# Sparse feed-forwards by inverted routing: tiles gather their token rows, results go back to token order, and a ring slot reads an expert's weights once

### What is the reference?

```python
x = x + attn_a(layernorm(x))
x = x + ffn(layernorm(x))
x = x + attn_b(layernorm(x))
x = x + ffn(layernorm(x))

def ffn(x):                       # 8 experts, 2 per token, hidden size 512
    scores = sigmoid(x @ gate_W) * route_scale
    topk_scores, topk_idx = top_k(scores, 2)
    topk_w = topk_scores / topk_scores.sum(-1, keepdims=True)
    # for each token: its two experts' outputs, weighted
    y_e = gelu(x @ W1[e] + b1[e]) @ W2[e] + b2[e]
    shared = gelu(x @ Ws1 + bs1) @ Ws2 + bs2
    return sum(topk_w * y_e) + shared
```

### Which lines change?

The ranking is turned round on the chip. Each pair's place is split into a column of 128 and a row in it; VectorE builds one-hot tensors of both, and 32 matmuls sum into PSUM, for each place, which token and which choice stands there. From these come two index tensors. The normalized rows are written to DRAM as they are, in token order (XN), by SyncE. GpSimd gathers each tile's rows from there, 128 at a time, and scatters each 128 rows of results to where the pair stands in token order in YS. The results are then read back by SyncE in plain order, and the output is stored from ScalarE's queue. XS, its zeroing and the scatter of rows are gone. The tiles are taken in the order 0, 8, 16, 1, 9, 17, and so on, so that ring slot k mod 3 holds a run of consecutive sorted tiles; where a tile has the same expert as the one before it in its slot, the indices of seven of eight partitions get 1024 added and lie over the bound, for which the gather moves nothing. The rows of padding are treated alike: seven of eight lie out of bounds. One partition in eight (the set kept) is always moved.

```diff
+NCOL = 2 * NTILE
+TILE = [8 * (k % 3) + k // 3 for k in range(NTILE)]
+NYS = 4096 + 128 * NCOL
...
+        for i in range(4):
+            sync_results(e, 0, i)
...
+        for lt in range(NLT):
+            e.wait_ge(sm["ln_norm"], FFN_LN[f] * 16 + lt + 1)
+            e.dma_start(XN[ts(lt), :], xtok[:, lt, :]
+                        ).then_inc(sm["d_xn"], 16)
+
+    def sync_results(e, f, i):
+
+        if i >= 4:
+            e.wait_ge(sm["f_res"], f * 16 + (i - 4) // 2 + 1)
+        e.dma_start(yg[i % 4],
+                    YS[0:4096, :].rearrange("(l p c) d -> l p c d", p=128, c=2)
+                    [i // 2, :, i % 2, :]).then_inc(sm["d_yg"][i % 4], 16)
...
+        def at(idx, c):
+            return bass.IndirectOffsetOnAxis(ap=idx[:, c:c + 1], axis=0)
+
+        def weights1(k):
+            if k >= 3:
+                e.wait_ge(sm["f_w1"], 4 * (f * NTILE + k - 3) + 4)
+            e.indirect_dma_start(w1r[k % 3], None, W1_b.rearrange(
+                "e p m k c -> (e p) (m k c)"), at(widx, TILE[k]),
+                bounds_check=lim[0], oob_is_err=False
+                ).then_inc(sm["d_w1"][k % 3], 16)
+
+        def weights2(k):
+            if k >= 3:
+                e.wait_ge(sm["f_w2"], 2 * (f * NTILE + k - 3) + 2)
+            e.indirect_dma_start(w2r[k % 3], None, W2_b.rearrange(
+                "e p h c -> (e p) (h c)"), at(widx, TILE[k]),
+                bounds_check=lim[0], oob_is_err=False
+                ).then_inc(sm["d_w2"][k % 3], 16)
+
+        def rows(k):
+            if k >= 3:
+                e.wait_ge(sm["f_t"], 2 * (f * NTILE + k - 3) + 2)
+            for a in range(2):
+                e.indirect_dma_start(xs[:, k % 3, a, :], None, XN,
+                                     at(xidx, 2 * TILE[k] + a),
+                                     bounds_check=lim[1], oob_is_err=False
+                                     ).then_inc(sm["d_xs"][k % 3], 16)
+
+        def results(k):
+            for a in range(2):
+                q = 2 * k + a
+                e.wait_ge(sm["f_yev"], f * NTILE * 2 + q + 1)
+                e.indirect_dma_start(YS, at(yidx, 2 * TILE[k] + a),
+                                     ysb[:, q % 4, :], None,
+                                     bounds_check=lim[2], oob_is_err=False
+                                     ).then_inc(sm["d_ys"][q % 4], 16)
+
+
+        lim = [e.to_reg(n) for n in (1023, L - 1, NYS - 1)]
+        weights1(0)
+        weights2(0)
+        e.wait_ge(sm["d_xn"], (f + 1) * 256)
+        e.wait_ge(sm["f_xidx"], f + 1)
+        for k in range(3):
+            rows(k)
+        e.wait_ge(sm["f_sw1"], (f + 1) * 16)
+        for k in (1, 2):
+            weights1(k)
+            weights2(k)
+        rows(3)
+        for k in range(NTILE):
+            if k + 4 < NTILE:
+                rows(k + 4)
+            if k + 3 < NTILE:
+                weights1(k + 3)
+            if k >= 1:
+                results(k - 1)
+                if k + 2 < NTILE:
+                    weights2(k + 2)
+        results(NTILE - 1)
         if f == 0:
             gpsimd_bweights(e)
...
-            e.wait_ge(sm["d_xs"][j % 3], slot_loads(f, j) * 16)
+            e.wait_ge(sm["d_xs"][j % 3], slot_loads(f, j) * 32)
...
+        e.wait_ge(sm["f_oh"], f + 1)
+        for g in [*range(16, 32), *range(16)]:
+            n = 3 if g >= 16 else 2
+            mm = e.matmul(psB[:, 512:512 + n * NCOL], ohb[:, g, :],
+                          ohx[:, g, 0:n, :].rearrange("p a c -> p (a c)"),
+                          start=(g == 16), stop=(g == 15))
+        mm.then_inc(sm["f_map"], 1)
...
+        for lt in range(NLT):
+            e.wait_ge(sm["f_res"], 16 + lt + 1)
+            e.dma_start(OUT[ts(lt), :], stream[:, lt, :]
+                        ).then_inc(sm["d_out"], 16)
...
+        done(e.tensor_scalar(phi, p12, 1.0 / 128.0, -63.5 / 128.0,
+                             op0=Alu.mult, op1=Alu.add))
+        done(e.tensor_scalar(phi, phi, 12582912.0, 12582912.0,
+                             op0=Alu.add, op1=Alu.subtract))
+        e.scalar_tensor_tensor(plow, phi, -128.0, p12, op0=Alu.mult,
+                               op1=Alu.add)
+        e.wait_ge(sm["d_xn"], (f + 1) * 256)
+        done(e.tensor_tensor(
+            ohx[:, :, 2, :], phi.unsqueeze(2).broadcast_to([128, 32, NCOL]),
+            colno.unsqueeze(1).broadcast_to([128, 32, NCOL]), Alu.is_equal))
+        e.tensor_tensor(ohb, plow.unsqueeze(2).broadcast_to([128, 32, 128]),
+                        iota.unsqueeze(1).broadcast_to([128, 32, 128]),
+                        Alu.is_equal)
+        e.tensor_scalar(ohx[:, :, 0, :], ohx[:, :, 2, :], pidx1, None,
+                        op0=Alu.mult)
+        for c in range(2):
+            i = e.tensor_tensor(
+                ohx[:, ts(c, 16), 1, :], ohx[:, ts(c, 16), 2, :],
+                ltno.unsqueeze(2).broadcast_to([128, 16, NCOL]), Alu.mult)
+        i.then_inc(sm["f_oh"], 1)
+
+
+        done(e.tensor_tensor(
+            rcmpt, incl.unsqueeze(1).broadcast_to([128, NTILE, 8]),
+            tno.unsqueeze(2).broadcast_to([128, NTILE, 8]), Alu.is_le))
+        done(e.tensor_reduce(rte, rcmpt, axis=AX, op=Alu.add))
+        done(e.tensor_scalar(rte, rte, 7.0, None, op0=Alu.min))
+        e.memset(rsk[:, 0:1], 0.0)
+        e.tensor_scalar(rwi, rte, 128.0, pidx, op0=Alu.mult, op1=Alu.add)
+        done(e.tensor_tensor(rsk[:, 1:NTILE], rte[:, 1:NTILE],
+                             rte[:, 0:NTILE - 1], Alu.is_equal))
+        done(e.tensor_tensor(rsk, rsk, skipc, Alu.mult))
+        e.tensor_tensor(widx[:], rwi, rsk, Alu.add
+                        ).then_inc(sm["f_widx"], 1)
...
+        e.wait_ge(sm["f_map"], f + 1)
+        done(e.tensor_copy(rmap.rearrange("p a c -> p (a c)"),
+                           psB[:, 512:512 + 3 * NCOL]))
+        mp, ml, mc = (rmap[:, i, :] for i in range(3))
+        e.tensor_scalar(rno, mp, 0.0, None, op0=Alu.is_equal)
+        done(e.scalar_tensor_tensor(rtk, ml, 128.0, mp, op0=Alu.mult,
+                                    op1=Alu.add))
+        e.scalar_tensor_tensor(rxi, rno, padx, rtk, op0=Alu.mult, op1=Alu.add)
+        e.tensor_tensor(rno, rno, pady, Alu.mult)
+        done(e.scalar_tensor_tensor(ryi, rtk, 2.0, mc, op0=Alu.mult,
+                                    op1=Alu.add))
+        e.tensor_scalar(xidx, rxi, -1.0, None, op0=Alu.add)
+        done(e.tensor_tensor(ryi, ryi, rno, Alu.add))
+        e.tensor_scalar(yidx, ryi, -2.0, None, op0=Alu.add
+                        ).then_inc(sm["f_xidx"], 1)
+        e.wait_ge(sm["f_xidx"], f + 1)
...
+    kept = i128 % 8 == i128 // 8 // 2
+    place = np.stack([i128, i128 + 1, np.where(kept, i128, 4096 + i128) + 1,
+                      0 * i128], axis=1)
+    nowhere = (np.where(kept, 4096, 16384) + i128)[:, None] + (
+        128 * np.arange(NCOL)[None, :]) + 2
+    more = np.array([k not in (0, 8, 16) for k in range(NTILE)])
+    skip = 1024 * more[None, :] * ~kept[:, None]
```

More of the change, by code:

```diff
@@ L76, in build_nc @@
     HeadSel = din("headsel", [32, 2048])
-    RouteF = din("route_f", [128, 112])
-    RouteB = din("route_b", [128, 392])
+    RouteF = din("route_f", [128, 230])
+    RouteB = din("route_b", [128, 536])
     OUT = nc.dram_tensor("out", [L, D], F32, kind="ExternalOutput").ap()
@@ L90, in build_nc @@
     Ws2_b = dscr("ws2_b", [128, 4, 1024]).ap()
-    XS = dscr("xs", [NTILE * 256, D]).ap()
-    YS = dscr("ys", [NTILE * 256, D], F32).ap()
+    XN = dscr("xn", [L, D]).ap()
+    YS = dscr("ys", [NYS, D], F32).ap()
     TBLh = dscr("tbl", [NHEAD, TW])
@@ L108, in build_nc @@
         "d_pbw1", "d_tbl", "d_wkv", "d_wo", "d_wq",
-        "d_b2", "d_scat", "d_ws", "d_zero", "f_b1", "f_first", "f_gb",
-        "f_gelu", "f_gext", "f_gl", "f_gsum", "f_gtr", "f_m", "f_pos", "f_rank",
+        "d_b2", "d_xn", "d_ws", "f_oh", "f_map", "f_xidx", "f_b1", "f_first", "f_gb",
+        "f_gelu", "f_gext", "f_gl", "f_gsum", "f_gtr", "f_m", "f_rank",
         "f_res", "f_rt", "f_sgelu", "f_sig", "f_sres", "f_sw1", "f_sw2",
@@ L180, in build_nc @@
     gext = sbuf("gext", [128, 16, 9], BF16)
-    posu = sbuf("posu", [128, 2, 16], mybir.dt.uint32)
     widx = sbuf("widx", [128, NTILE], mybir.dt.uint32)
     b1all = sbuf("b1all", [128, NTILE, 4], F32)
-    routef = sbuf("routef", [128, 112], F32)
-    routeb = sbuf("routeb", [128, 392], BF16)
+    routef = sbuf("routef", [128, 230], F32)
+    routeb = sbuf("routeb", [128, 536], BF16)
     psA_h = stack.enter_context(nc.psum_tensor("psA", [128, 2048], F32))
@@ L250, in build_nc @@
     b2e = cb(arD, 2048, [1024])[0:9, :]
-    zrow = cb(arC, 8192, [1024])
+    xidx = arC.ap().bitcast(mybir.dt.uint32)[:, 4096:4096 + NCOL]
+    yidx = arC.ap().bitcast(mybir.dt.uint32)[:, 4160:4160 + NCOL]
+    ohx = cb(arA, 7680, [32, 3, NCOL])
+    ohb = cb(arA, 12288, [32, 128])
     xs = cb(arA, 0, [3, 2, 1024])
@@ L265, in build_nc @@
     tno, pidx, eno = routef[:, 80:103], routef[:, 103:104], routef[:, 104:112]
```

(41 more changed lines are left out.)

### Where does the old version spend its time?

How to read it: one execution, slowest core, us unless ns; L and a number is a source line. 1 busy time by engine, 2 the same in 40 slices (tenths; PEclk the granted TensorE clock), 3 DMA queues, 4 the chain that set the end, 5 groups by cost and what they waited for, 6 DMA issues and landing times.

```text
span 2525.4 us, 29580 instructions; the slowest of 8 cores (2442.2 to 2525.4 us)
## 1 busy us (share of the span) xinstructions
PE 1643.0 (65%) x9067; PEld 717.5 (28%) x9067; DVE 1294.6 (51%) x1825; ACT 1174.0 (46%) x1773; POOL 246.5 (10%) x280
## 2 busy tenths in 40 slices
PE   0674766656666956688682777677789564878730
PEld 0231212111212333255451331111223331555420
DVE  1543467656767775133335745555666851323234
ACT  0564589968888701011110248787897410111100
POOL 1001000000000003211111200000000022111123
PEclk9896888978888977799895896788899776989875
DMA  6060459940000002289997431111110022699968
GB/s 175 0 192 8 70 60 109 109 67 9 9 1 1 1 34 104 90 294 321 320 297 221 150 68 42 42 38 38 67 63 5 34 92 100 215 324 333 321 214 275
DMA packets 84777, 310.31 MB, mean 123 GB/s; under 512 B 10512, under 2 KB 13072, under 8 KB 71634
## 3 DMA queue, kind: packets, MB, share of 16 engines
q0 software_dynamic: 37008, 181.85, 28.9%
q1 hardware_dynamic: 45314, 118.18, 13.6%
q10 hardware_dynamic: 2304, 8.39, 1.0%
HBM read 257.82 MB, written 104.40 MB: 143 GB/s over the span
## 4 chain that ended last, share of the span: by engine, by line
PE 44%; DMA 17%; issue 15%; DVE 11%; ACT 10%; another core or an unknown queue 1%; SPq 1%; ACTq 0%; POOL 0%; DVEq 0%; POOLq 0%
DMA arA<-xs 10%; PE psB L748 7%; PE psA L783 4%; PE psB L1033 4%; PE psA L869 3%; PE psB L883 3%; ACT arC L1225 3%; PE psB L842 3%; PE psA L944 2%; PE psA L1012 2%; PE psB L783 2%; DMA arD<-ys,posu 2%; PE psA L828 2%; DMA ys<-arA 2%; ACT arD L1151 2%
## 5 line engine op out<-in xcount | busy, mean ns | idle before, releaser
L1225 ACT ACTIVATE arC<-psA 128x1024 bf16<-128x1024 f32 (+1 forms) x320 | 272.7, 901 | 68.1 <-PE psA L1012 35.2
L1672 DVE TENSOR_TENSOR arD<-arC,arA 128x1024 bf16<-128x1024 bf16 (+1 forms) x320 | 189.4, 611 | 193.3 <-ACT arC L1225 149.2
L1180 ACT ACTIVATE arA<-psA,b1all 128x256 bf16<-128x256 f32 x184 | 76.7, 470 | 440.7 <-PE psA L869 440.4
L783 PE MATMUL psA<-arA 64*128 64x512 bf16 x684 | 178.2, 431 | 120.4 <-ACT arD L1151 120.4
L1568 DVE COPY arA<-psB 128x1024 f32<-128x1024 f32 x92 | 112.7, 1225 | 231.6 <-PE psB L883 223.1
L1151 ACT ACTIVATE arD<-psA 128x1024 bf16<-128x1024 f32 x171 | 175.0, 1023 | 101.9 <-PE psA L783 78.3
L1033 PE MATMUL psB<-arD,arC 128*128 128x512 bf16 (+3 forms) x640 | 205.1, 409 | 25.1 <-DVE arD L1672 24.9
L748 PE MATMUL psB<-xnT,arC 128*128 128x512 bf16 x768 | 191.4, 397 | 37.2 <-DMA arC<-w_inT_t 37.2
L1421 DVE TENSOR_REDUCE Sa<-xn_tok 128x1 f32<-128x1024 f32 x128 | 156.0, 1219 | 87.0 <-ACT xn_tok L1157 87.0
L1012 PE MATMUL psA<-arA,arC 64*128 64x512 bf16 (+3 forms) x640 | 129.7, 397 | 81.6 <-ACT arC L1225 76.5
L1421 DVE TENSOR_REDUCE Sa<-arC 128x1 f32<-128x1024 f32 x128 | 155.1, 1211 | 18.3 <-ACT arC L1157 18.3
(11 more groups left out here) (297 smaller groups left out, 2740.8 us busy)
## 6 DMA issues: line engine op xcount, KB each, us to landing
ys<-arA SPq DMA_DIRECT2D x92, 512.0 KB
arA<-xs SPq DMA_DIRECT2D x46, 512.0 KB
w_b<-W_t POOLq DMA_DIRECT2D x2, 8192.0 KB, 126.1
xs<-arC SPq DMA_DIRECT2D x1, 11776.0 KB, 38.4
stream<-x ACTq DMA_DIRECT2D x16, 512.0 KB, 15.3
arA<-tbl SPq DMA_DIRECT2D x8, 1024.0 KB, 5.6
out<-stream SPq DMA_DIRECT2D x16, 512.0 KB, 4.3
arC<-w_inT_t POOLq DMA_DIRECT2D x24, 256.0 KB, 7.8
```

The lines of the kernel that those rows point to most:

```text
L783: mm = e.matmul(abank(2 * v + h)[:, ts(mc, 512)], qkb[hs, p % 2, 0, ts(qt)], qkb[hs, p % 2, 1, ts(2 * half + mc, 512)], start=True, stop=True)
L1225: e.activation(ering[:, r % 3, :, a:512], sbank(n)[:, :, a:512], AF.Exp, bias=-CSTAB, scale=0.125).then_inc(sm["b_exp"], 1)
L1672: e.tensor_tensor(pring[:, r % 4, :, a:512], ering[:, r % 3, :, a:512], ebv(g, x0, 512 - a), Alu.mult).then_inc(sm["b_mul"], 1)
```

### How long did it take before?

| | |
|---|---|
| median of three timed runs | 2504.76 us (2504.34 to 2554.9) |
| the profiled execution's own time | 2527.89 us |
| its span on the slowest core (core 5) | 2525.4 us |
| spans of the 8 cores | 2442.2 to 2525.4 us |
| busy: PE, DVE, ACT, POOL | 1643.0, 1294.6, 1174.0, 246.5 us |
| DMA moved | 310.31 MB |
| of these by GpSimd's queue (q0) and SyncE's (q1) | 181.85 and 118.18 MB |

### What happened to the run time?

Faster: a run takes 3.6% less time than it did.

The changed kernel takes 2411.74 us (median of four runs, 2402.91 to 2435.07), where the kernel before took 2504.76 us in the runs that the prediction had, and 2529.83 us with a fourth one of 2587.74. The ratio is 0.9638, with a 95% interval of 0.9552 to 0.9724: 3.6% faster; the medians 2504.76 and 2411.74 us lie 93 us apart.

A forecast was written before the change was run, and what follows sets the result against it. Transfers were taken to bound the expert tiles, then TensorE; tiles -100, scatters -30, routing +28, combination -12 and query weights +8 gave -106 us from 2504.76 us, put at 2395 us, between 2325 and 2445.

The forecast's parts named there:

- Bytes bound the tiles before: Expert tiles, both feed-forwards: transfers bind, DMA engines 91 to 94% busy; about 82 MB each would fall to 50 MB.
- Then TensorE binds at 180 us, or 200 us at its present clock of 0.91, 207 us in all: Expert tiles after the change: TensorE binds, full-load bursts add a little; 50 us less in each feed-forward.
- The scatters give back 15 us each time: Before the tiles, each feed-forward: removing the 32 row scatters, coinciding with 26 us of nearly idle TensorE, returns 15 us.
- The longer routing costs 14 us each time: Before the shared layer, each feed-forward: added VectorE and TensorE routing work costs an estimated 14 us.
- The last combination, 12 us less: Final combination, 99.4 us before: reading linearly and issuing without GpSimd saves 12 us.
- The query weights come 8 us later: First feed-forward: query weights are issued behind the last results, adding 8 us.
- If the bounds check doubles the cost on GpSimd, 2650 us: Expert tiles, rival: six indirect transfers make tiles 14.5 us, stages 334 us each, kernel near 2650 us; slower given 0.04.

### Why was the prediction right, and where its terms were wrong?

The forecast was 2395 us, between 2325 and 2445; the kernel took 2411.74 us. It was faster because the block of 32 scatters went (taken out of the kernel before by itself, it gives 58 us), and because fewer bytes move in a tile stretch that transfers had bound (the stretches of a core that nothing holds up fell from 246 to 252 us to 182; the slowest core got 33 us from its two). The forecast saving of 106 us (which gives 2399, put down as 2395) came to 93, but two of its terms were far off, in opposite directions, and for one reason that it did not know. On the slowest core of the two profiles, the tiles gave 33 us where 100 were forecast, and the shared stretches, routing included, 52 where 2 were. That the total came out near is in part luck.

- **Bytes bound the tiles before: right.** The DMA engines were 91 to 94% busy there. With every tile reading its whole weights again, and everything else of the change kept, the tile stretches of six cores take 219 to 226 us, with the DMA engines at 87 to 97%; with skipping, a core that nothing holds up takes 182 us. From the 246 to 254 us of before, some 41 us per stretch are the skipped weights, and some 25 to 30 us are the fewer bytes of rows and results. That holds for cores that nothing holds up; the kernel's own time was 2413.03 us without the skipping in an execution in which no core lagged, as much as with it.
- **"Then TensorE binds at 180 us, or 200 us at its present clock of 0.91, 207 us in all": wrong, both ways.** On the cores that nothing holds up it is 182 us, with a granted clock of 0.99 to 1.00 in the middle, where TensorE is busy 175 to 180 us of 180; before, it was 0.90 where TensorE was busy 174 of 221 us. On the slowest core it is 220 and 251 us. What the term left out is that six indirect DMAs per tile, each about 1 us of GpSimd, slow down TensorE, VectorE and ScalarE on about half of the cores. The main cause of what the change failed to gain is this: with the results stored by plain DMAs from SyncE, four indirect DMAs per tile are left, the kernel takes 2330.56 us, and all cores need 181 to 187 us per tile stretch. With those plain stores and the gathers of rows cut in two, six indirect DMAs per tile again with 2% more bytes, one half is back at 211 to 225 us and the kernel, on another chip, at 2411 to 2464 us.
- **"The scatters give back 15 us each time": right in kind, much too small.** On the slowest core the shared stretch fell from 115.6 and 126.6 us to 95.1 and 95.4 although the routing grew longer: 33 and 44 us came back. The kernel before with its scatters taken out takes 2453.73 us, 0.9768 of its time with them (58 us less), and its two halves become equal. The row was there to be read: TensorE worked 2.42 us of 26 while GpSimd scattered, and VectorE 1.29. The prediction took only part of that as the scatters' doing, and it had not compared the cores: on cores 0 to 3 TensorE worked on through the same scatters, at 82 us for the stretch.
- **"The longer routing costs 14 us each time": right.** Cores 0 to 3 go from 82 to 95 us, 13 us.
- **"The last combination, 12 us less": about right.** It fell from 100.7 to 91.3 us on the slowest core and from 104.1 to 91.5 on core 2. **"The query weights come 8 us later":** the gap up to the projection grew by 5.9 and 2.3 us.
- **"If the bounds check doubles the cost on GpSimd, 2650 us": did not happen.** A checked gather takes 1036 ns of GpSimd and a checked scatter 995, against 962 for an unchecked scatter. But that rival looked at the right engine. GpSimd's own time did not run out (it was busy 124.98 us of 220.40); how densely it issues was the price, and the other engines paid.

For the slowest core the sum is, in us: shared stretches -20.5 and -31.2, tiles -31.1 and -2.1, combination -9.4, the rest +2.4, together -91.9. For core 2, never held up, it is +12.8 and +13.6, -67.7 and -64.0, -12.6, the rest -0.3: together -118.2. The change is a larger one than the metric shows.

In the Trainium skill, "DMA: Bandwidth & Descriptors" says (Issuing engines are not separate DMA queues) that starting DMAs from other engines saves only the time to start them. Here the gain was larger, and the measurement decides: storing the results by SyncE's plain DMAs in place of GpSimd's indirect ones took 81 us off the kernel, while GpSimd, at 124.98 us busy of 220.40, had not been full. That run changed the kind of DMA with the issuing engine, so it does not tell the two apart.

What stays open is how the issuing on GpSimd reaches the other engines, why mostly four cores are hit together and the other four not, and which it will be: cores 4 to 7 in the first profiles, cores 0 to 3 (once only 0 and 1) in those of the experiments, and cores 0 and 1 besides 4 to 7 in one stretch of the changed kernel. No run here took that apart. The matmuls that drip have their operands, so for them it is no wait for data; whether instructions, semaphores or something else comes late was not tried.

### What carries over to other kernels?

Where a stretch is bound by transfers, not moving what a buffer already holds pays: out-of-bounds indices made the weight loads of 28 of 46 tiles small on the slowest core (worked out from 133.31 MB on GpSimd's queue against 184.67 MB with whole loads) at no cost to GpSimd, and gave 41 us per stretch on cores that nothing held up. Count indirect DMAs per time as a price of their own: leave to GpSimd only what must be indirect, and give plain stores and loads to another engine, even when GpSimd seems to have time. And look at all the cores first: a difference between two groups at equal clock can point to a cost that the waits of the slowest core show only as "issue" or "remote".

### What did the runs show of the hardware that was not expected?

- Within 32 indirect scatters, one per 1.23 us, there are 24.8 us in which four of eight cores nearly stand still (TensorE busy 2.63 to 4.75 us, VectorE 0 to 1.69, ScalarE 0), while the other four work on (TensorE 23.21 to 23.43 us), at 201 to 218 GB/s on all.
- The delay goes with the number of indirect DMAs per time, not with their bytes: at four per tile (two weight gathers with either two row gathers or two scatters) every core needs 181 to 188 us for 23 tiles, at six per tile four to six of them need 205 to 251 us, with scatters or, in the split form, without. With whole weights, where a tile takes longer anyway, two cores do (246 to 259 us, the other six 219 to 226).
- Under the delay single matmuls follow each other at gaps of 0.5 to 1.5 us, in place of 32 in 3.66 us.
- An indirect DMA in which seven of eight indices lie out of bounds takes GpSimd as long as a full one: the gathers of second weights take 1027 ns on average whether tiles skip or not (988 to 1036 ns and 990 to 1036 ns). A gather of 64 rows takes 954 ns where one of 128 takes 1036, so cutting a gather in two nearly doubles its price on GpSimd.
